# A linear-attention and gated-FFN layer: x transposed by DMA from chunk 8 on, the gate weights and gate groups moved forward, the last output block in two halves

**Profile.** How to read it: one execution, slowest core, us unless ns; L and a number is a source line. 1 busy time by engine, 2 the same in 40 slices (tenths; PEclk the granted TensorE clock), 3 DMA queues, 4 the chain that set the end, 5 groups by cost and what they waited for, 6 DMA issues and landing times.

```text
span 1263.7 us, 18381 instructions; the slowest of 8 cores (1258.1 to 1263.7 us)
## 1 busy us (share of the span) xinstructions
PE 1221.7 (97%) x6722; PEld 590.0 (47%) x6850; DVE 700.3 (55%) x1098; ACT 379.4 (30%) x642; POOL 220.6 (17%) x296
## 2 busy tenths in 40 slices
PE   5699999999999999999999999999999999999997
PEld 3355555555544444444444444444444444444443
DVE  4367777776736544654465355536544653565366
ACT  4666667654220131023103301320131023003200
POOL 2254554532201100110010011001100110110011
PEclk9899999999999999999999999999999999999999
DMA  9667767421881201210121012002201220211011
GB/s 164 199 155 179 166 165 177 125 80 29 139 175 51 84 17 43 74 52 17 67 68 50 24 61 84 17 34 67 67 17 50 68 66 1 67 67 50 1 51 58
DMA packets 40890, 98.86 MB, mean 78 GB/s; under 512 B 4321, under 2 KB 12642, under 8 KB 38754
## 3 DMA queue, kind: packets, MB, share of 16 engines
q1 hardware_dynamic: 34320, 75.64, 17.7%
q0 software_dynamic: 6336, 22.02, 11.3%
q10 hardware_dynamic: 146, 0.00, 0.0%
HBM read 90.31 MB, written 29.36 MB: 95 GB/s over the span
## 4 chain that ended last, share of the span: by engine, by line
PE 93%; DMA 2%; DVE 2%; issue 1%; ACT 1%; POOL 0%; SPq 0%; DVEq 0%; ACTq 0%
PE pb L352 35%; PE pb L333 35%; PE pb L250 11%; PE pb L371 4%; PE pb L263 4%; DMA wv_sb<-wv 1%; PE pb L237 1%; DMA XB<-x_tok 1%; DVE AT L683 1%; PE pb L299 1%; PE pb L310 1%; PE pb L278 1%; PE pb L270 1%; PE pb L317 1%; DVE K L678 0%
## 5 line engine op out<-in xcount | busy, mean ns | idle before, releaser
L352 PE MATMUL pb<-pj_sb,HF 128*128 128x512 bf16 x2007 | 449.3, 379 | 2.2
L333 PE MATMUL pb<-XRF,fc_sb 128*128 128x512 bf16 x1756 | 385.9, 379 | 1.9
L352 PEld LDWEIGHTS pb<-pj_sb,HF 128*128 128x128 bf16 x2048 | 200.4, 98 | 241.6
L727 DVE TENSOR_TENSOR HF<-RL,pb 128x512 bf16<-128x512 bf16 x256 | 175.8, 687 | 232.2 <-ACT RL L570 232.2
L333 PEld LDWEIGHTS pb<-XRF,fc_sb 128*128 128x128 bf16 x1792 | 175.3, 98 | 211.4
L570 ACT ACTIVATE RL<-pb 128x512 bf16<-128x512 f32 x256 | 153.1, 598 | 322.2 <-PE pb L333 313.3
L986 POOL TENSOR_TENSOR OT<-OT,XO 128x512 f32<-128x512 f32 x63 | 79.7, 1265 | 806.6 <-DVE OT L757 806.6
L742 DVE SCALAR_TENSOR_TENSOR AC<-pb,AC 128x512 bf16<-128x512 f32 x256 | 176.7, 690 | 7.8
L575 ACT ACTIVATE TG<-AC 128x512 bf16<-128x512 bf16 x64 | 40.3, 629 | 432.7 <-DVE AC L742 432.7
L738 DVE TENSOR_SCALAR AC<-pb 128x512 bf16<-128x512 f32 x64 | 44.2, 691 | 157.4 <-PE pb L352 157.4
L749 DVE SCALAR_TENSOR_TENSOR GG<-TG,AC 128x512 bf16<-128x512 bf16 x64 | 45.3, 708 | 39.1 <-ACT TG L575 39.0
(11 more groups left out here) (88 smaller groups left out, 868.8 us busy)
## 6 DMA issues: line engine op xcount, KB each, us to landing
XB<-x_tok SPq DMA_DIRECT2D x32, 512.0 KB, 7.3
XO<-x_tok SPq DMA_DIRECT2D x64, 256.0 KB, 3.0
out<-OT SPq DMA_DIRECT2D x64, 256.0 KB, 2.3
fc_sb<-fc POOLq DMA_DIRECT2D x16, 512.0 KB, 7.5
pj_sb<-pj POOLq DMA_DIRECT2D x16, 512.0 KB, 12.4
XRF<-xr_s SPq DMA_DIRECT2D x7, 1024.0 KB, 4.8
xr_s<-XRB SPq DMA_DIRECT2D x4, 1024.0 KB, 6.8
xr_s<-XRA SPq DMA_DIRECT2D x4, 1024.0 KB, 6.8
```

The costliest lines, as they stand in the source:

```text
L333: m = e.matmul(fbank(f), fc[:, (ft * 8 + dk) * P:(ft * 8 + dk + 1) * P], xr[:, dk * SW:(dk + 1) * SW], start=dk == 0, stop=dk == 7)
L352: m = e.matmul(bank[3 + n % 3], HF[:, ft * SW + t * CH:ft * SW + (t + 1) * CH], pj[:, ft * D + d * FH:ft * D + (d + 1) * FH], start=ft == ...
L727: e.tensor_tensor(out=HF[:, ft * SW:(ft + 1) * SW], in0=RL[f % 2][:], in1=fbank(f), op=ALU.mult)._wait_ge(a_rf, f + 1).then_inc(v_h, 1)
```

**Starting point.**

| | before |
|---|---|
| median of 3 runs (1264.17 to 1478.07) | 1264.46 us |
| the profiled execution: its own time, its span | 1265.25 us, 1263.7 us |
| PE busy | 1221.7 us, 97% of the span |
| DVE, ACT, POOL busy | 55%, 30%, 17% |
| chain that ended last | PE 93%, DMA 2%, DVE 2%, issue 1% |
| PE busy in 40 to 60 us, granted clock there | 12.55 us, 0.74 |
| PE busy in 200 to 240 us, granted clock there | 39.47 us, 1.00 |
| DMA engines' busy share, 120 to 160, 160 to 200, 200 to 240 us | 0.70, 0.63, 0.71 |
| wv landed; x 4 landed; wg issued | 35.4, 40.3, 44.66 us |

**Task.**

```python
xn = layernorm(x)
q, k = elu(xn @ WQ.T) + 1, elu(xn @ WK.T) + 1     # 8 heads of 64
v    = xn @ WV.T
S, z = g*S + k v^T, g*z + k                       # over the tokens, g = sigmoid(decay)
y    = (q S) / (q z + eps) * sigmoid(xn @ Wg.T + bg)
s    = y @ WO.T                                   # 1024 wide
h    = relu(xn @ Wfc.T) ** 2                      # 4096 wide
p    = h @ Wproj.T
cnt  = spikes of a 5-step threshold neuron driven by p, / 5
out  = x + s * silu(cnt)
```

**Change tried.**

- wg is loaded right behind wv, and the four gate groups of stage 0 run ahead of the next q. x 4 to 7 wait for the first half of wg.
- The x of chunks 8 to 31 is transposed by a DMA (XN to XR, 128 x 1024 in bf16), issued on the sync engine ahead of the store of y. TensorE's transposes, VectorE's copies and their waits are gone for these chunks; a stage waits for its four DMAs before its first group. The store of XR is issued one chunk later than before.
- Chunk 8 is normalised as the first eight are.
- While the attention runs, at most two weight pieces are loaded for every three chunks, and 16 instead of 20 in all; the other four are issued behind that loop.
- The last output block is worked in two halves of 256 columns, each with a store of its own; the block ahead of it runs in the order of the others.

```diff
-    GORDER = ([(0, kind, i) for kind in "qkv" for i in range(4)]
-              + [(0, "g", 0), (0, "g", 1)] + [(1, "q", i) for i in range(4)]
-              + [(0, "g", 2), (0, "g", 3)]
+    GORDER = ([(0, kind, i) for kind in KINDS for i in range(4)]
+              + [(1, "q", i) for i in range(4)]
...
# TensorE
+        def pjl(h):
+            if h == 0:
+                e.wait_ge(v_ac, 5 * (NL - 3) + 5)
+            for ft in range(NFT):
+                m = e.matmul(lbank(h)[:, 0:HW], HF[:, ft * SW + 3 * CH:ft * SW + 4 * CH],
+                             pj[:, ft * D + FH + h * HW:ft * D + FH + (h + 1) * HW],
+                             start=ft == 0, stop=ft == NFT - 1)
+            m.then_inc(p_pl, 1)
...
+        for i in range(4):
+            if i % 2 == 0:
+                e.wait_ge(d_wt["wg"][i // 2], 16)
+            bank_free(gnum(0, "g", i))
+            qkg(0, "g", i)
...
-                def nextx():
-                    if cx < NCH:
-                        e.wait_ge(v_k2, ca + 1)
-                        xt(cx)
-
                 if s > 1 and s < NS and i == 0:
-                    e.wait_ge(v_xr, 4 * s + 4)
+                    for h in range(2):
+                        e.wait_ge(d_xt[h], 16 * (2 * s - 2))
...
                 if s > 1:
                     group("k")
-                    nextx()
                 group("v")
-                if s == 1:
-                    nextx()
...
-                if cx < NCH:
-                    e.wait_ge(v_xr, cx + 1)
-                else:
-                    e.wait_ge(v_k2, ca + 1)
+                e.wait_ge(v_k2, ca + 1)
                 ytr(ca)
...
-        for n in (NB - 2, NB - 1):
-            pjs(n)
-        for n in (NB - 2, NB - 1):
-            wom(n)
+        for h in range(2):
+            pjl(h)
+        wom(NL)
# VectorE
-        bn(4)
-        bn(5)
-        bn(6)
-        xrcopy(4)
-        xrcopy(5)
-        bn(7)
...
+        for c in range(4, 8):
+            bn(c)
+        for c in range(4, 8):
+            xrcopy(c)
...
# GpSimd
-                if npiece < 20:
+                if npiece < min(16, (ca + 1) * 2 // 3):
                     fload(npiece)
                     npiece += 1
# sync engine
+        def xturn(c):
+            s = c // 4
+            e.wait_ge(*xn_ready(c))
+            if c % 4 == 0:
+                e.wait_ge(p_g, gnum(s - 2, "g", 3) + 1)
+                e.wait_ge(d_xs[s % 2], 16 * (s // 2))
+            e.dma_start_transpose(out=tok(XR[s % 2], c, 8), in_=XN[c % 2][:]
+                                  ).then_inc(d_xt[c % 2], 16)
...
-        e.wait_ge(d_wt["wv"][1], 16)
+        e.wait_ge(d_wt["wg"][0], 16)
         for c in range(4, 8):
             xload(c)
-        e.wait_ge(d_wt["wg"][1], 16)
         for c in range(8, min(12, NCH)):
             xload(c)
         xstore(0)
+        if NCH > 8:
+            xturn(8)
         xstore(1)
         for s in range(1, NS + 1):
             for i in range(4):
                 c = 4 * (s + 2) + i
                 if c < NCH:
                     xload(c)
-                if i == 3 and s + 1 < NS:
-                    xstore(s + 1)
+                if c - 3 < NCH:
+                    xturn(c - 3)
+                if i == 0 and 1 < s < NS:
+                    xstore(s)
                 ystore(4 * (s - 1) + i)
```

More of the change, by code:

```diff
@@ L31, in build_program @@
     NG = 16 * NS
+    NX0 = min(9, NCH)
     assert T % SW == 0 and NS >= 2
@@ L151, in build_program @@
     d_ys = [sem(f"d_ys{i}") for i in range(2)]
+    d_xt = [sem(f"d_xt{i}") for i in range(2)]
     d_xl, d_yl = sem("d_xl"), sem("d_yl")
@@ L169, in build_program, with lbank, lhalf @@
     g_ot = sem("g_ot")
+    p_pl, v_cl, a_tl, v_gl, v_ol, d_ol = [
+        sem(n) for n in ("p_pl", "v_cl", "a_tl", "v_gl", "v_ol", "d_ol")]
+    NL, HW = NB - 1, FH // 2
+    def lbank(h):
+        return bank[(3 + NL % 3, 0)[h]]
+    def lhalf(ap, h):
+        return ap[:, h * HW:(h + 1) * HW]
     def tok(b, c, n):
@@ L182, in build_program @@
     NE = 20
-    GORDER = ([(0, kind, i) for kind in "qkv" for i in range(4)]
-              + [(0, "g", 0), (0, "g", 1)] + [(1, "q", i) for i in range(4)]
-              + [(0, "g", 2), (0, "g", 3)]
+    GORDER = ([(0, kind, i) for kind in KINDS for i in range(4)]
+              + [(1, "q", i) for i in range(4)]
               + [(1, kind, i) for i in range(4) for kind in "kvg"]
               + [(s, kind, i) for s in range(2, NS) for i in range(4) for kind in KINDS])
-    GBANK0 = (0, 1, 2, 4, 5, 6, 7, 0, 1, 2, 4, 5, 6, 4, 0, 1, 2, 7, 5, 6)
+    GBANK0 = (0, 1, 2, 4, 5, 6, 7, 0, 1, 2, 4, 5, 6, 4, 5, 6, 0, 1, 2, 7)
     GNUM = {key: n for n, key in enumerate(GORDER)}
@@ L221, in xn_ready @@
     def xn_ready(c):
-        return (a_xn0, c + 1) if c < 8 else (g_xn, c - 7)
+        return (a_xn0, c + 1) if c < NX0 else (g_xn, c - NX0 + 1)
     def fbank(f):
@@ L412, in pe_program @@
             qkg(1, "q", j, 0, 2 * CH)
[L413 to L416, removed]
         xt(6)
@@ L422, in pe_program @@
             qkg(1, "q", j, 2 * CH, SW)
-        e.wait_ge(d_wt["wg"][1], 16)
-        for i in range(2, 4):
-            bank_free(gnum(0, "g", i))
-            qkg(0, "g", i)
         for s in range(1, NS + 1):
             for i in range(4):
-                ca, cx = 4 * (s - 1) + i, 4 * (s + 1) + i
+                ca = 4 * (s - 1) + i
                 def group(kind):
@@ L504, in pe_program @@
             else:
-                for n in range(8 * s, min(8 * s + 8, NB - 2)):
+                for n in range(8 * s, min(8 * s + 8, NL)):
                     wom(n)
                     pjs(n)
-        for n in (NB - 2, NB - 1):
-            pjs(n)
-        for n in (NB - 2, NB - 1):
-            wom(n)
+        for h in range(2):
+            pjl(h)
+        wom(NL)
     def act_program(e):
@@ L523, in lnsum @@
             e.wait_ge(d_xb[c % 4], 16 * (c // 4 + 1))
-            e.wait_ge(p_xt, c - 1)
+            if c < 10:
+                e.wait_ge(p_xt, c - 1)
+            else:
+                e.wait_ge(d_xt[c % 2], 16 * ((c - 8) // 2))
             e.activation(XN[c % 2][:], XB[c % 4][:], AF.Identity,
@@ L528, in lnsq @@
         def lnsq(c):
-            e.wait_ge(a_sum, c - 7)
-            e.wait_ge(g_mean, c - 7)
+            e.wait_ge(a_sum, c - NX0 + 1)
+            e.wait_ge(g_mean, c - NX0 + 1)
             st = STATS[c % 4]
@@ L603, in act_program @@
         vcopy(0, 1)
-        xnorm0(4)
         vcopy(0, 2)
@@ L610, in act_program @@
         vcopy(0, 3)
-        for c in range(5, 8):
-            xnorm0(c)
         gate(0, 0)
+        xnorm0(4)
         gate(0, 1)
[L615 to L619, removed]
+        xnorm0(5)
         gate(0, 2)
+        xnorm0(6)
         gate(0, 3)
+        xnorm0(7)
+        phi(1, "q", 0)
+        phi(1, "q", 1)
+        if NX0 > 8:
+            xnorm0(8)
+        phi(1, "q", 2)
+        phi(1, "q", 3)
         for s in range(1, NS):
@@ L644, in act_program @@
                 tanh(n)
-        tanh(NB - 1)
+        e.wait_ge(v_gg, NL - 1)
+        for h in range(2):
+            e.activation(lhalf(TG[NL % 2], h), lhalf(AC[NL % 2], h), AF.Tanh, scale=0.1
+                         )._wait_ge(v_cl, 5 * h + 5).then_inc(a_tl, 1)
     def dve_program(e):
@@ L660, in xrcopy @@
         def xrcopy(c):
[L661 to L664, removed]
+            e.tensor_copy(out=tok(XR[c // 4], c, 8), in_=tiles(TB, 8)
                           )._wait_ge(p_xt, c + 1).then_inc(v_xr, 1)
@@ L803, in dve_program @@
                         ).then_inc(v_su, 1)
-        xrcopy(6)
-        xrcopy(7)
+        for c in range(4, 8):
+            bn(c)
+        for c in range(4, 8):
+            xrcopy(c)
+        if NX0 > 8:
+            bn(8)
         for i in range(4):
@@ L818, in dve_program @@
                     phi(s, "q", i)
-                if cx < NCH and s > 1:
-                    xrcopy(cx)
                 if s < NS:
@@ L824, in dve_program @@
                     hmul(4 * i + 1)
-                if cx < NCH and s == 1:
-                    xrcopy(cx)
                 norm(ca)
@@ L852, in dve_program @@
                 gg(n)
[L853 to L863, removed]
+                ot(n)
+        e.wait_ge(d_out[NL % 3], 16 * (NL // 3))
+        e.wait_ge(d_xo[NL % 3], 16 * (NL // 3 + 1))
+        for h in range(2):
+            y, ac = lbank(h)[:, 0:HW], lhalf(AC[NL % 2], h)
+            e.tensor_scalar(out=ac, in0=y, scalar1=THS[0], scalar2=1.0, op0=ALU.is_gt,
+                            op1=ALU.mult)._wait_ge(p_pl, h + 1).then_inc(v_cl, 1)
+            for k in range(1, 5):
+                e.scalar_tensor_tensor(out=ac, in0=y, scalar=THS[k], in1=ac, op0=ALU.is_gt,
+                                       op1=ALU.add)._wait_ge(v_cl, 5 * h + k).then_inc(v_cl, 1)
+        e.wait_ge(p_wo, NB)
+        for h in range(2):
+            ac, gh, oh = [lhalf(b, h) for b in (AC[NL % 2], GG[NL % 2], OT[NL % 3])]
```

(44 more changed lines are left out.)

**Predicted.** TensorE was taken to bound the kernel, running almost without a gap in the attention stages. Gains of 10.6 (transposes), 4 (start) and 2.5 us (end) took 1264.5 to 1247.5; predicted 1248 us, range 1238 to 1275.

**Outcome.** The kernel now needs 0.6% less time.

The median went from 1264.48 to 1257.91 us (11 runs each, 1251.94 to 1450.19 for the changed kernel). The ratio is 0.994, with a 95% interval of 0.9928 to 0.9953: faster by 0.6% by the ratio, by 6.6 us between the medians, where 16.5 us had been forecast. (Medians here are over all runs; the ratios leave out the runs that something outside the kernel disturbed.) The profiled execution took 1261.35 us, with a span of 1259.8 us on its slowest core.

What follows compares the result with a forecast made beforehand.

Steps and rivals of the forecast that it cites:

- The step that failed: Attention stages: each of 24 added DMA transposes has about one 8.41 us step to land, with DMA engines some 70% busy.
- The transposes taken off TensorE: Attention stages: TensorE sheds 0.44 us a chunk for 24 chunks, 10.6 us; VectorE's dropped copies were off the path.
- The start: Before chunks 4 and 5: gate groups fill TensorE's idle gap, new idle precedes the next q; 4 of 6.4 us kept.
- The end: Last output block: two halves let the first half's counts and tanh run under the second's matmuls, saving 2.5 us.
- The sum: Whole kernel: 10.6 + 4 + 2.5 = 17 us gained, from 1264.5 to 1247.5 us.
- The rival that was named: Attention: transposes hold queue, x late, 24 steps grow about 2 us each; about 1305 us; slower by over 2%: 0.22.

**Why the prediction was right in sign and wrong in size.**

**The main cause.** The changed kernel gained 6.6 us (1264.48 to 1257.91) and not 16.5. Some 7 of the missing 10 us go to DMA transposes of x that land 9 to 16 us after their issue, where the others take at most 8.9; some 3 go to the start and the end, which gave 3.0 us and not 6.5. Late landings were seen on six of the eight cores in the one execution traced, in stage 1 or 4, and cost a core 2 to 9 us each time: TensorE's wait, and the lower clock granted to it behind the wait (on the slowest core 6.0 + 1.4 us and 3.3 + 1.8 us). The slowest of eight cores sets the time. What makes them late are the weight pieces of GpSimd's queue (1 MB of fp32 read, written as bf16) in flight beside them: with all pieces moved behind the attention loop no landing on eight cores took over 5.6 us and every stage from 2 to 6 took 33.6 us; with one piece a chunk instead of two for three chunks 68 of 192 landings took over 9 us, against 13, and the kernel was slower than the one before by a ratio of 1.0208. The bytes alone don't do it: plain loads of the same 1 MB in place of the pieces, which write twice as much, made landings longer (median 4.6 us, longest 9.8) but left all those stages at 33.6 us (one 33.7).

**The step that failed** is that each transpose has about one 8.41 us step to land and will do so, with DMA engines some 70% busy and a third fewer pieces to make room; the sum put the landings at nothing. They measured up to 16.2 us. The step took a free share of the engines for a promise of latency. A share is a sum of packet times, and those are not fixed: where a transpose landed after 14.8 us the share was 1.38 at 130 GB/s, on another core, where that of the same chunk landed after 7.2, 1.10 at 268. The prediction also named one waiter, the next stage. There is a nearer one: ScalarE needs the transpose's source buffer back for the chunk after next, and it waited 4.03 us for a landing of 14.8, so there were 10.8 us of room.

**The transposes taken off TensorE: right.** 24 chunks at 0.44 us were forecast, 10.6 us. Stages 2 to 6 went from 35.4 to 33.6 us, 0.45 a chunk, on every core where no transpose was late. The step of 8.85 us became 8.41, which is the 0.44 of the transposes alone, so the copies that VectorE drops were off the path, as said.

**The start: less than half of what was estimated.** Of 6.4 us of idle time before two chunks' transposes, 4 were to be kept. With the TensorE transposes of the later chunks put back, the start of stage 2 came 1.7 us earlier in the mean of eight cores (97.0 against 98.7 us). The four gate groups fill the old gap, but behind it TensorE now waits 6.2 us for VectorE instead of 3.0: 4.2 for its copies between the transposes, and 2.0 for the QF of the next stage, which two of the gate groups covered before. Behind that last wait TensorE's granted clock fell to 0.50, the lower of its two levels (1.2 of 2.4 GHz), on seven of eight cores, and stage 1 took 30.9 to 31.0 us there; it took 29.3 on the core whose clock stayed at 1.00, and 28.9 to 29.1 in the kernel before. The prediction had no term for the clock.

**The end: mis-sized.** 2.5 us were estimated. From the end of the last projection to the end of the span it is indeed 7.8 us instead of 10.35 (means over the cores), but that projection ends 0.9 us later, counted from the start of the second part, so 1.6 are left. VectorE's counts on half the columns take 0.43 us against 0.70, not half.

**The sum.** With the transposes put back on TensorE and everything else as changed, the kernel gained 3.0 us; 24 chunks shorter by 0.45 are 10.8; 1264.5 less 13.8 is 1250.7, and the fastest runs of the changed kernel are at 1251.94 and 1253.19. The remaining 7.2 us to the median are put down to the late transposes; one execution was traced. The rival that was named, transposes that occupy the queue so long that x comes late, at about 1305 us, is near in time to what one piece a chunk gives (1295.16), but not in mechanism: no engine waited for a load of x in the attention stages there, and what TensorE and ScalarE waited for were the transposes themselves. The slow transposes were foreseen only as a load on the queue, not as slow beside the pieces.

**Open.** A piece differs from a plain load in its conversion to bf16, its queue and its packets (4096 bytes against 8192), and it was issued behind the transpose instead of ahead of it; which of these a transpose can't stand was not tried apart. Why it is stages 1 and 4 is read from the program and the trace only: stage 4 is the one stage where a step with the 1 MB store of XR has a piece and the next step has one too, and stage 1 has pieces in two steps running behind two such stores; moving a piece out of those steps was not tried. A strict order, each waiting for the other to land, is no remedy: landings stayed under 7 us, but a piece and a transpose in turn take 11.3 us of an 8.41 us step, and the kernel took 1268.01 us, a ratio of 1.0017 to the kernel before.

**What to carry to other kernels.**

Before work is moved from a full engine to DMA, ask what else will be in flight when it runs and from which queue, and price the landing against its nearest waiter, a source buffer that must come free included; an average busy share says little about either. Where all cores must finish, read every core: a delay that hits each core now and then is paid nearly in full by the slowest. Count with a wait of TensorE also the lower clock behind it. Test such a suspicion with three runs: without the neighbour, with more of it, and with the same bytes of another kind.

**What the runs showed of the hardware.**

- A DMA transpose of 128 x 1024 in bf16 landed in 3.0 to 5.6 us, median 3.1, over eight cores with no weight piece in flight. The Trainium skill's "Advanced Engine Details and Errata", section X-Bar Transpose (TRN2), says that such transposes are as fast as regular DMAs. The trace agrees in that run: on its slowest core the median is 3.1 us for the transpose of 256 KB, 2.6 for a plain store and 3.7 for a plain load of as much. It does not agree beside pieces of GpSimd's queue at one a chunk, where landings reached 24.7 us.
- The slowing is mutual: the longest landing of a piece of fc was 9.9 us beside TensorE's transposes in the kernel before (11.3 with them put back into the changed one) and 23.6 beside the DMA's at one piece a chunk.
- A wait of 6.0 us of TensorE cost more than itself. After it the granted clock was 0.50, the lower of its two levels (1.2 of 2.4 GHz), in 99 to 101 us and 0.79 in the mean of 101 to 103, and eight matmuls took 3.17 us where they take 1.73 at a clock of 1.00. With TensorE's transposes put back, every core had a wait of 2.04 us at the start of its attention stages; the clock fell behind it on seven and stayed at 1.00 on one.
